# Expert weights loaded during the last attention batch, into places of their own, in an attention and mixture-of-experts layer on one core

## The chip, the core and the metric

The kernel runs on one core of a Trainium2 chip. The core has TensorE (PE, matmuls), VectorE (DVE), ScalarE (ACT), GpSimd (POOL) and SyncE (SP), which only issues DMAs here, and 16 DMA engines that all queues share. Each engine executes its own instructions in order; engines meet at semaphores. The metric is the device time of one execution in microseconds, the median of several runs.

## What is computed

Eight sequences of 512 tokens with 256 channels pass one pre-norm layer in float32: causal attention with 16 heads of 16 channels, then a mixture of 64 experts with the best 8 for every token.

```
x = x + attention(layernorm(x), w_attn, w_proj)
x = x + moe(layernorm(x))

# moe, m = 4096 tokens, E = 64, I = 96, CAP = 2*512*8//64 = 128 rows an expert
probs = softmax(x @ router_weight);  topw, topi = top_k(probs, 8);  topw /= topw.sum(-1)
xe    = the first CAP tokens of every expert, in token order      # the rest are dropped
h     = silu(xe @ gate_proj) * (xe @ up_proj)                     # 256 -> 96
ye    = h @ down_proj                                             # 96 -> 256
out   = scatter_add(ye * topw)
```

Attention's inputs are random, and the expert and router weights are eight times the usual draw. An expert has 0.295 MB of weights, all 64 together 18.9 MB.

## The kernel before

**Attention** is a software pipeline written out by hand. `walk` calls `body(i, rep)` for i from -1 to 10 (a loop on the chip for the middle batches, straight code at both ends), and body i holds pieces of several batches: scores of batch i, the second half of batch i-1's transposed scores and probabilities, normalization and q, k, v of batch i+1, and the output projection, second norm, router and ranks of batches i-2 and i-3. A body has eight steps p (two heads each) of five pieces f, and tables (`JOBS` for PE, `ACT_AT`, `DVE_AT`, `POOL_AT`) say which job stands behind which piece. `due` is the wait on a semaphore for a batch's count.

PE computes every score twice: once as rows (`max_fill`, L670), from which DVE takes row maxima (L845), and once transposed (`exp_fill`, L686), with the negative maxima as three added rows of `Qs`. These rows come by DMA: DVE splits the maxima of four heads (`nparts`), PE turns them, ACT copies them to `npT`, and SP writes them into `Qs` (`negmax_rows`, L321, three DMAs for each group g of four heads). `exp_fill` waits for group g's rows at the group's first head. In body i PE does the transposed scores of heads 8 to 15 of batch i-1 in steps 0 to 3 and those of heads 0 to 7 of batch i in steps 4 to 7; so group 1 (head 4) is needed at step 6. `value_part` (L701) is the product of probabilities and V. Then come `o` (transpose and division), `yT`, `proj`: DVE adds the input again (`xb`, loaded at L351) into `x2` (L776), and everything after it, the second norm, router logits, top 8, `table_d` rows and the ranks of tokens within experts (`first`), hangs on `x2`.

SP's order in a body is: `xa` of batch i+2, `xb` of batch i-2, the negmax rows of the batch before (group 3), the store of `table_d` of batch i-3, of `acc0` (x2) of batch i-2, negmax rows group 0, stores of the split q and k and reloads of them as stacks (`Ks`, `Qs`, L339; none for the last two bodies with scores), negmax rows groups 1 and 2, zeroes into `acc1`. SP's DMAs go out in this order through one queue. The last bodies hold only what is left: body 7 has batch 7's scores, body 8 their second half, body 9 projection, norm and router of batch 7, body 10 its ranks.

**The experts** start when attention's block has ended on all engines. POOL gathers an expert's 128 rows of `table_d` by an indirect DMA (`gather`, L979), six ahead (LEAD) in a ring of eight, and adds weighted results into one of two accumulators in DRAM by an indirect DMA with addition (`add`, L990), even experts into `acc0`, odd into `acc1`. An add waits until the add before it into the same accumulator has landed. PE turns the rows (L1117), multiplies by gate and up (L1130) and down (L1139); ACT and DVE do the activation and the weighting. SP loads gate, up and down weights (`wg`, `wu`, `wd`, three DMAs of 0.393 MB) in groups of four experts (GRP) into two halves of a ring: the first two groups at the stage's start, each later one as soon as its half is free. At the end SP reads both accumulators batch by batch into `ga` and `gb` (L953 to L957), two batches in flight, DVE adds them to `res` (L1069), ACT issues the stores.

Of the kernel before, what the change touches and what calls it, by code (L numbers as in the profile page):

```python
# [70 lines left out]
KB_OF_PART = ((0, 3), (1, 2))  # L71

# [27 lines left out]
def attention(nc, x, w_attn, w_proj, w_router, parts_d, acc0, acc1, table_d, first):  # L100
# [4 lines left out]
    with ExitStack() as ctx:  # L105
# [6 lines left out]
        wqkv = sb("wqkv", [P, CC, 3 * C])  # L112
        wp = sb("wp", [P, CC, C])
# [6 lines left out]
        xa = sb("xa", [P, TT, C])  # L120
        xb = sb("xb", [P, TT, C])
        xn = sb("xn", [P, TT, C])
        xnT = sb("xnT", [P, CC, T])
# [5 lines left out]
        part = [sb(f"part{n}", [P, 4, T], BF16) for n in range(3)]  # L129
        rest = sb("rest", [P, 2, T])  # L130
        Qs = [sb(f"Qs{n}", [P, H, T], BF16) for n in range(2)]
        Ks = [sb(f"Ks{n}", [P, H, T], BF16) for n in range(2)]
        Va = [sb(f"Va{n}", [P, TT, H, 2 * D]) for n in range(2)]
        junk = sb("junk", [P, MBANKS * T], BF16)
# [4 lines left out]
        pT = sb("pT", [P, 2 * GH, PW])  # L139
        oT = sb("oT", [P, NG, T])  # L140
# [172 lines left out]
        def _(sp):  # L313
            def body(i, rep):
# [551 lines left out]
def experts(nc, gate, up, down, acc, table_d, first, out):  # L866
    GRP = 4
    RING = 2 * GRP
    LEAD = 6
    with ExitStack() as ctx:  # L870
# [5 lines left out]

        spread = sb("spread", [P, CAP])
# [6 lines left out]
        wg = sb("wg", [P, 2, GRP, 2 * I])  # L884
        wu = sb("wu", [P, 2, GRP, 2 * I])
        wd = sb("wd", [I, 2, GRP, C])
# [7 lines left out]
        ga = sb("ga", [P, 2, 4, C])  # L894
        gb = sb("gb", [P, 2, 4, C])
        res = sb("res", [P, 2, 4, C])
# [12 lines left out]
        s_w = [sem(f"expert_weights_in{n}") for n in range(2)]  # L909
# [13 lines left out]
        s_in = [sem(f"sums_in{n}") for n in range(2)]  # L923
        s_res = sem("result_ready")
        s_out = [sem(f"result_stored{n}") for n in range(2)]

        block = ctx.enter_context(nc.Block())

        gate_v = gate.rearrange("(q e) (p j) i -> q p e (j i)", e=GRP, j=CC)
        up_v = up.rearrange("(q e) (p j) i -> q p e (j i)", e=GRP, j=CC)  # L930
        down_v = down.rearrange("(q e) i c -> q i e c", e=GRP)
# [4 lines left out]
        def _(sp):  # L936
            def load(q, n):
                sp.dma_start(wg[:, n, :, :], gate_v[q]).then_inc(s_w[n], 16)
                sp.dma_start(wu[:, n, :, :], up_v[q]).then_inc(s_w[n], 16)
                sp.dma_start(wd[:, n, :, :], down_v[q]).then_inc(s_w[n], 16)  # L940
# [257 lines left out]
```

## Time and profile before

| | us |
|---|---|
| runs, median (of three) | 860.55 |
| runs, lowest to highest | 857.82 to 861.89 |
| span of the profiled execution | 854.9 |
| experts' first instruction | 572.5 |
| first add, last add issued | 592.27, 810.66 |
| first read of the sums | 811.77 |

Over the span PE is busy 604.1 us (71%), DVE 502.9 (59%), ACT 363.6 (43%), POOL 350.8 (41%). Times below are microseconds from the span's start. A DMA row of SP is the issue, not the transfer. A bracket behind a row gives how long the engine was idle before it, and what ended that.

### The profile page before, as it was taken

The page shows a single profiled execution, that of the slowest core. Times are in us where ns is not written, and L with a number is a line of the kernel's source. Part 1 is how long each engine was busy: PE and PEld are TensorE (multiplying, and loading weights), DVE is VectorE, ACT ScalarE, POOL GpSimd, SP SyncE. Part 2 cuts the span into 40 slices and gives each one's busy share as a digit, 9 for nine tenths or more (in the row PEclk, how much of TensorE's full clock was granted, in tenths as well). Part 3 has the DMA queues.
Part 4 walks back from the last instruction along what each step waited for, and adds up shares of the span by engine and source line. Part 5 has one row for each costly group of instructions (what it writes and reads, how often), then busy time and mean ns, then how long its engine had stood idle before and what let it go on. Part 6 is the DMA issues. An engine that isn't in the chain of part 4 may idle for free. (4 is left out here: it accounts for less than half of the span.)

```text
span 854.9 us, 15073 instructions
## 1 busy us (share of the span) xinstructions
PE 604.1 (71%) x3810; PEld 361.6 (42%) x3810; DVE 502.9 (59%) x2127; ACT 363.6 (43%) x753; POOL 350.8 (41%) x537
## 2 busy tenths in 40 slices
PE   3388697897996996997996998515586566665400
PEld 1133244444544543544554454315475454454300
DVE  1486476676886885887896995762343333342322
ACT  2235474684684683684674776202121111111100
POOL 2523242252341341341341433005777676676700
PEclk9877799899998998998998999757777879878855
DMA  2657519329239149149167112125878777767489
GB/s 101 123 109 155 121 59 162 104 79 198 80 98 198 61 114 189 59 111 187 58 137 138 58 51 81 56 76 136 199 155 183 166 156 164 163 142 187 67 285 310
DMA packets 110493, 112.77 MB, mean 132 GB/s; under 512 B 6864, under 2 KB 108112, under 8 KB 110416
## 3 DMA queue, kind: packets, MB, share of 16 engines
q1 hardware_dynamic: 93088, 87.70, 43.1%
q0 software_dynamic: 12288, 18.88, 11.9%
q10 hardware_dynamic: 5040, 5.31, 1.8%
q8 instruction: 30, 0.49, 0.3%
q14 instruction: 47, 0.39, 0.2%
HBM read 72.42 MB, written 39.06 MB: 130 GB/s over the span
## 5 line engine op out<-in xcount | busy, mean ns | idle before, releaser
L845 DVE CUSTOM_DVE_ANT_0 junk<-ps_max,causal 128x512 bf16<-128x512 f32 (+3 forms) x512 | 226.5, 484 | 87.5 <-PE ps_max L670 83.7
L557 ACT ACTIVATE pT<-ps_exp 128x512 f32<-128x512 f32 x320 | 179.9, 593 | 110.7 <-PE ps_exp L686 109.3
L439 POOL TENSOR_SCALAR_AFFINE_SELECT pT<-pT 128x256 f32<-128x256 f32 (+1 forms) x320 | 117.4, 374 | 263.6 <-ACT pT L557 261.3
L686 PE MATMUL ps_exp<-Qs,Ks 99*128 99x512 bf16 (+3 forms) x512 | 127.4, 312 | 41.8 <-DMA Qs<-npT 40.6
L670 PE MATMUL ps_max<-Ks,Qs 96*128 96x512 bf16 (+3 forms) x512 | 129.9, 319 | 22.9 <-DMA Qs<-parts_d 11.5
L990 POOL DMA_INDIRECT acc_d<-ys,sidx x64 | 101.5, 1586 | 51.2 <-DVE gidx L1024 20.5
L701 PE MATMUL ps_pv<-pT,Va 128*32 128x512 f32 (+3 forms) x1024 | 100.7, 466 | 2.2 <-ACT oT L491 2.2
L670 PEld LDWEIGHTS ps_max<-Ks,Qs 96*128 96x128 bf16 x512 | 44.6, 101 | 125.7 <-DVE rowmax L845 47.1
L1117 PE MATMUL ps_x<-ident,xe 128*128 128x128 f32 x128 | 33.5, 351 | 76.7 <-DMA xe<-table_d,gidx 76.7
L1079 ACT ACTIVATE xeT<-ps_x 128x256 f32<-128x256 f32 x64 | 24.6, 384 | 144.1 <-PE ps_x L1117 144.1
L686 PEld LDWEIGHTS ps_exp<-Qs,Ks 99*128 99x128 bf16 x512 | 45.0, 100 | 73.1 <-issue 24.6
L979 POOL DMA_INDIRECT xe<-table_d,gidx x64 | 63.3, 989 | 22.0 <-issue 16.1
L1117 PEld LDWEIGHTS ps_x<-ident,xe 128*128 128x128 f32 x128 | 23.4, 206 | 94.2 <-DMA xe<-table_d,gidx 88.7
L1048 DVE TENSOR_SCALAR ys<-ps_y,wcol 128x256 f32<-128x256 f32 x64 | 31.0, 484 | 52.2 <-PE ps_y L1139 50.2
L588 PE MATMUL ps_job<-xnT,wqkv 128*128 128x512 f32 x128 | 60.8, 611 | 0.8 <-ACT xnT L505 0.8
L1044 DVE COPY sidx<-dst_idx 128x1 int32 (+1 forms) x64 | 9.7, 152 | 83.7 <-DMA acc_d<-ys,sidx 83.6
L1139 PE MATMUL ps_y<-wd,hT 96*128 96x256 f32 x128 | 49.8, 476 | 6.9 <-DVE hT L1035 4.6
L455 POOL TENSOR_TENSOR part<-rest,part 128x512 bf16<-128x512 f32 x32 | 37.0, 1157 | 39.6 <-ACT part L512 35.4
L1130 PE MATMUL ps_h<-xeT,wg 128*96 128x128 f32 x256 | 49.0, 325 | 0.0
L1130 PE MATMUL ps_h<-xeT,wu 128*96 128x128 f32 x256 | 48.0, 320 | 0.0
L823 DVE FIND_INDEX8 found<-count 128x8 uint32<-128x576 f32 x64 | 47.7, 750 | 0.0
L845 DVE DVE_READ_ACCUMULATOR2_ANT rowmax<- 128x1 f32 x512 | 41.8, 82 | 0.0
(103 smaller groups left out, 879.9 us busy)
## 6 DMA issues: line engine op xcount, KB each, us to landing
parts_d<-part SPq DMA_DIRECT2D x96, 128.0 KB
Ks<-parts_d SPq DMA_DIRECT2D x16, 384.0 KB, 5.5
Qs<-parts_d SPq DMA_DIRECT2D x16, 384.0 KB, 7.3
wg<-in_L_ffn_gate_proj_dram SPq DMA_DIRECT2D x16, 384.0 KB, 4.1
wu<-in_L_ffn_up_proj_dram SPq DMA_DIRECT2D x16, 384.0 KB, 5.6
wd<-in_L_ffn_down_proj_dram SPq DMA_DIRECT2D x16, 384.0 KB, 7.2
table_d<-row SPq DMA_DIRECT2D x8, 640.0 KB, 3.1
xa<-in_L_attn_x_dram SPq DMA_DIRECT2D x8, 512.0 KB, 12.6
```

The costliest lines, as they stand in the source:

```text
L439: pool.affine_select(out=diag, in_=diag, compare_op=ALU.is_ge, fill=0.0, base=0, pattern=[[0, blocks], [1, P]], channel_multiplier=-1)\
L557: act.activation(dst, src, ACT.Exp, scale=SCALE).then_inc(s_exp, 1)
L588: mm = pe.matmul(ps_job[:, :], wqkv[:, a, c:c + P], xnT[:, a, :], start=(a == 0), stop=(a == CC - 1))
L670: mm = pe.matmul(ps_max[n % MBANKS][:, at:at + w], Qs[par][0:KROWS, h, P * qb:P * qb + P], Ks[par][0:KROWS, h, 0:w], start=True, stop=True)
L686: mm = pe.matmul(ps_exp[n % 2][:, at:at + w], Ks[par][0:MROWS, h, P * kb:P * kb + P], Qs[par][0:MROWS, h, P * kb:T], start=True, stop=True)
L701: mm = pe.matmul(ps_pv[32 * j:32 * j + 32, P * kb:T], Va[par][:, kb, h, :], pT[:, h % (2 * GH), at:at + T - P * kb], start=(kb == 0), stop ...
L845: dve.tensor_tensor_reduce(junk[:, o:o + w], ps_max[n % MBANKS][:, at:at + w], causal[:, T - w:T], 1.0, 0.0, ALU.add, ALU.max, rowmax[:, q ...
L979: pool.indirect_dma_start(out=xe[:, k, :], out_offset=None, in_=table_d, in_offset=bass.IndirectOffsetOnAxis(ap=gidx[:, k:k + 1], axis=0))\
L990: pool.indirect_dma_start(out=acc[n], out_offset=bass.IndirectOffsetOnAxis(ap=sidx[:, k:k + 1], axis=0), in_=ys[:, k % 4, :], in_offset=No ...
L1117: mm = pe.transpose(ps_x[n][:, CAP * j:CAP * j + CAP], rows[:, j, :], ident[:, :])
L1130: mm = pe.matmul(ps_h[n][0:I, CAP * m:CAP * m + CAP], w[:, w_at[0], w_at[1], I * j:I * j + I], xeT[:, n, j, :], start=(j == 0), stop=(j == ...
L1139: pe.matmul(ps_y[n][:, 0:C], hT[:, n, :], wd[:, k // GRP, k % GRP, :], start=True, stop=True)\
```

## The change

The weights of all 64 experts get places of their own: 16 groups of 10,240 bytes in each partition, which lie over attention's tiles. Attention's tiles are declared in another order, so that those that are free early (`wqkv`, `xa`, `xn`, `xnT`, `part`, `rest`, `Qs0`, `Ks0`) lie lowest. SP loads groups 0 to 5 in body 7 and groups 6 to 15 in body 8, behind waits that say when the tiles under them are no longer read. The expert stage has no loads any more, and PE's expert loop is written out in full, with a wait on a semaphore of its own for each group. The final sums lie in the weights' room: SP reads all eight batches of `acc0` and then of `acc1` without waiting for sums, and DVE adds in place.

```diff
-def attention(nc, x, w_attn, w_proj, w_router, parts_d, acc0, acc1, table_d, first):
+def attention(nc, x, w_attn, w_proj, w_router, parts_d, acc0, acc1, table_d, first, load_group):
...
                 if on(0):
                     negmax_rows(i, rep % 2, 0)
+                if isinstance(i, int) and i == B - 1:
+
+                    sp.wait_ge(s_v_mm, 2 * B)
+                    sp.wait_ge(s_pst, PST * B)
+                    for q in range(3):
+                        load_group(sp, q)
+                    sp.wait_ge(s_sT, NF * (B - 1))
+                    for q in range(3, 6):
+                        load_group(sp, q)
...
                 if on(0):
                     sp.dma_start(acc1_v[i], zeros[:, :].unsqueeze(1).to_broadcast([P, TT, C])).then_inc(s_acc, 16)
+
+                if isinstance(i, int) and i == B:
+
+                    sp.wait_ge(s_sT, NF * B)
+                    sp.wait_ge(s_max, MAXIMA * B)
+                    sp.wait_ge(s_pv, NG * B)
+                    for q in range(6, NGRP - 1):
+                        load_group(sp, q)
+                    sp.wait_ge(s_o_mm, TT * B)
+                    load_group(sp, NGRP - 1)
...
-            load(0, 0)
-            load(1, 1)
-            with sp.Fori(1, E // RING) as r:
-                for n in range(2):
-
-                    sp.wait_ge(s_y_mm, r * RING + (GRP * (n + 1) - RING))
-                    load(r * 2 + n, n)
-
-            for n, (buf, s_added) in enumerate(((ga, s_sc[0]), (gb, s_sc[1]))):
-                sp.wait_ge(s_added, 16 * E // 2)
-                for b in range(2):
-                    sp.dma_start(buf[:, b, :, :], acc_v[n][b]).then_inc(s_in[b], 16)
-            for b in range(2, B):
-                sp.wait_ge(s_res, b - 1)
-                sp.dma_start(ga[:, b % 2, :, :], acc_v[0][b]).then_inc(s_in[b % 2], 16)
-                sp.dma_start(gb[:, b % 2, :, :], acc_v[1][b]).then_inc(s_in[b % 2], 16)
             for n in range(2):
-                sp.wait_ge(s_out[n], 16 * B // 2)
+                sp.wait_ge(s_sc[n], 16 * E // 2)
+                for b in range(B):
+                    sp.dma_start(sums[:, n, b, :, :], acc_v[n][b]).then_inc(s_in[b], 16)
+            sp.wait_ge(s_out, 16 * B)
...
             for b in range(B):
-                dve.wait_ge(s_in[b % 2], 32 * (b // 2 + 1))
-                if b >= 2:
-                    dve.wait_ge(s_out[b % 2], 16 * (b // 2))
-                dve.tensor_tensor(res[:, b % 2, :, :], ga[:, b % 2, :, :], gb[:, b % 2, :, :], ALU.add)\
+                dve.wait_ge(s_in[b], 32)
+                dve.tensor_tensor(sums[:, 0, b, :, :], sums[:, 0, b, :, :], sums[:, 1, b, :, :], ALU.add)\
                    .then_inc(s_res, 1)
...
+        base = nc.sbuf_base + -nc.sbuf_base % 32
+        s_w = [ctx.enter_context(nc.semaphore(f"expert_weights_in{q}")) for q in range(NGRP)]
...
+        def load_group(sp, q):
+            sp.dma_start(wg[q][:, :, :], gate_v[q]).then_inc(s_w[q], 16)
+            sp.dma_start(wu[q][:, :, :], up_v[q]).then_inc(s_w[q], 16)
+            sp.dma_start(wd[q][:, :, :], down_v[q]).then_inc(s_w[q], 16)
```

In body 7 SP's order before was, from the store of batch 5's x2 to the zeroes of batch 7 (`Qs<-npT` are negmax rows, groups 0, 1 and 2 of batch 7; a name in brackets is the semaphore waited for):

```order
L359 DMA acc_d<-x 128x4x256 [waits x2_ready]
L321 DMA Qs<-npT 1x4x512 [waits negmaxT_ready]
L321 DMA Qs<-npT 1x4x512 x2
L321 DMA Qs<-npT 1x4x512 [waits negmaxT_ready]
L321 DMA Qs<-npT 1x4x512 x2
L321 DMA Qs<-npT 1x4x512 [waits negmaxT_ready]
L321 DMA Qs<-npT 1x4x512 x2
L385 DMA acc_d<-zeros 128x4x256
```

Now the same stretch holds 18 weight DMAs between groups 0 and 1 (of the six weight groups the first and the fourth, which has a wait of its own, and the last DMA are shown; a number behind a weight's name only tells tiles apart):

```order
L324 DMA Qs<-npT 1x4x512 [waits negmaxT_ready]
L324 DMA Qs<-npT 1x4x512 x2
L1168 DMA wg_49<-in_L_ffn_gate_proj_dram 128x4x192 [waits parts_stored,v_in_psum]
L1169 DMA wu_65<-in_L_ffn_up_proj_dram 128x4x192
L1170 DMA wd_81<-in_L_ffn_down_proj_dram 96x4x256
...
L1168 DMA wg_52<-in_L_ffn_gate_proj_dram 128x4x192 [waits scoresT_in_psum]
...
L1170 DMA wd_86<-in_L_ffn_down_proj_dram 96x4x256
L324 DMA Qs<-npT 1x4x512 [waits negmaxT_ready]
L324 DMA Qs<-npT 1x4x512 x2
L324 DMA Qs<-npT 1x4x512 [waits negmaxT_ready]
```

So the rows of group 1, which the transposed scores of head 4 need, now stand behind 7.08 MB in SP's order, and those of group 2 behind the same.

In bodies 8 to 10 SP's order before was, from batch 6's x2 on:

```order
L359 DMA acc_d<-x 128x4x256 [waits x2_ready]
L351 DMA xb<-in_L_attn_x_dram 128x4x256 [waits x2_ready]
L356 DMA table_d<-row 128x4x320 [waits topk_steps]
L359 DMA acc_d<-x 128x4x256 [waits x2_ready]
L356 DMA table_d<-row 128x4x320 [waits topk_steps]
```

Now 30 weight DMAs stand ahead of `xb` of batch 7 (first and last weight group shown):

```order
L362 DMA acc_d<-x 128x4x256 [waits x2_ready]
L1168 DMA wg_55<-in_L_ffn_gate_proj_dram 128x4x192 [waits pv_in_psum,rowmax_ready,scoresT_in_psum]
L1169 DMA wu_71<-in_L_ffn_up_proj_dram 128x4x192
L1170 DMA wd_87<-in_L_ffn_down_proj_dram 96x4x256
...
L1168 DMA wg_64<-in_L_ffn_gate_proj_dram 128x4x192 [waits o_in_psum]
L1169 DMA wu_80<-in_L_ffn_up_proj_dram 128x4x192
L1170 DMA wd_96<-in_L_ffn_down_proj_dram 96x4x256
L354 DMA xb<-in_L_attn_x_dram 128x4x256 [waits x2_ready]
L359 DMA table_d<-row 128x4x320 [waits topk_steps]
L362 DMA acc_d<-x 128x4x256 [waits x2_ready]
L359 DMA table_d<-row 128x4x320 [waits topk_steps]
```

So `xb` moved from right behind batch 6's x2 to behind the wait for batch 7's last value product and 11.80 MB of weights.

## Rows read from the trace of the kernel before

**Rows 1.** The page's chain that ended last, by line.
```profile
DMA acc_d<-ys,sidx 13%; DMA xe<-table_d,gidx 5%; DMA gb<-acc_d 3%; PE ps_h L1130 2%; PE ps_y L1139 1%; PE ps_x L1117 1%; POOL acc_d L990 1%; DVE res L1069 1%; DVE ys L1048 0%; POOL xe L979 0%; DVE gidx L1024 0%; SPq L956 0%; DVE sidx L1044 0%; PE ps_idx L1107 0%; DVEq L1047 0%
```

**Rows 2.** Stretches: length, busy time (instructions) by engine, clock, DMA share, GB/s.
```profile
core 0: us, PE busy (x) PEld busy (x) DVE busy (x) ACT busy (x) POOL busy (x), PEclk, DMA share, GB/s
463.00:529.10 66.10, 62.59 (x500) 31.60 (x500) 53.47 (x226) 47.90 (x93) 25.91 (x64) 0.97 0.20 65
529.10:572.50 43.40, 18.13 (x96) 14.06 (x92) 30.59 (x107) 9.67 (x22) 1.27 (x2) 0.69 0.12 43
...
592.30:798.00 205.70, 134.03 (x711) 111.02 (x709) 73.78 (x354) 38.79 (x118) 148.47 (x115) 0.82 0.73 162
```

**Rows 3.** POOL, 592 to 798, by line: busy, mean ns, idle before.
```profile
L990 POOL DMA_INDIRECT acc_d<-ys,sidx x58 | 92.2, 1589 | 46.2 <-DVE gidx L1024 20.5 <-issue 13.7 <-DMA acc_d<-ys,sidx 10.4
L979 POOL DMA_INDIRECT xe<-table_d,gidx x57 | 56.3, 989 | 17.4 <-issue 14.3 <-DVE gidx L1024 2.4 <-DMA acc_d<-ys,sidx 0.6
```

**Rows 4.** POOL in order of time: start, duration, line, operation, idle before.
```profile
592.27 1.61 POOL L990 DMA_INDIRECT acc_d<-ys,sidx  x1 [6.46 <-DVE gidx L1024]
...
661.84 1.59 POOL L990 DMA_INDIRECT acc_d<-ys,sidx  x1 [2.50 <-DMA acc_d<-ys,sidx]
```

**Rows 5.** SP's issues in order of time (durations are issuing alone).
```profile
448.26 0.50 SPq L339 DMA_DIRECT2D Qs<-parts_d  x1
448.81 1.85 SPq L321 DMA_DIRECT2D Qs<-npT  x3
...
480.93 23.92 SPq L321 DMA_DIRECT2D Qs<-npT  x9
...
519.95 1.46 SPq L351 DMA_DIRECT2D xb<-in_L_attn_x_dram  x1
...
572.58 0.38 SPq L938 DMA_DIRECT2D wg<-in_L_ffn_gate_proj_dram  x1
...
651.68 0.37 SPq L938 DMA_DIRECT2D wg<-in_L_ffn_gate_proj_dram  x1
...
811.77 0.93 SPq L953 DMA_DIRECT2D ga<-acc_d  x2
```

**Rows 6.** VectorE in order of time: batch 7's x2.
```profile
542.64 0.69 DVE L776 TENSOR_TENSOR x<-ps_job,xb 128x512 f32<-128x512 f32 x1 [2.10 <-PE ps_job L615]
```

**Rows 7.** Short stretches, columns as in rows 2.
```profile
462.90:467.40 4.50, 4.46 (x21) 2.42 (x21) 0.78 (x4) 2.66 (x5) 0.70 (x2) 0.56 0.16 57
467.40:472.00 4.60, 4.60 (x37) 2.89 (x34) 3.03 (x13) 1.91 (x4) 0.86 (x3) 1.00 0.01 4
...
573.90:574.40 0.50, 0.00 (x0) 0.00 (x0) 0.15 (x1) 0.00 (x0) 0.24 (x1) 0.50 0.42 60
574.40:576.20 1.80, 0.66 (x2) 0.50 (x2) 0.89 (x9) 0.00 (x0) 0.00 (x0) 0.50 1.06 357
576.20:578.20 2.00, 0.00 (x0) 0.00 (x0) 0.21 (x4) 0.00 (x0) 1.13 (x1) 0.50 1.09 262
...
829.00:851.00 22.00, 0.00 (x0) 0.00 (x0) 6.13 (x6) 0.00 (x0) 0.00 (x0) 0.50 1.04 353
```

**Rows 8.** DMA landings (us) from 448.7, 577.07, 592.5; GB/s in fortieths, 816 to 855.
```profile
Qs<-parts_d SPq DMA_DIRECT2D x1, 128.0 KB, 14.0
...
xe<-table_d,gidx POOLq DMA_INDIRECT x1, 8.1
...
xe<-table_d,gidx POOLq DMA_INDIRECT x1, 3.0
...
GB/s 383 160 367 381 268 0 43 154 378 385 384 383 382 386 385 384 308 381 386 372 250 272 357 382 382 333 385 385 382 277 295 387 384 388 381 256 6 192 340 5
```

**Rows 9.** TensorE in order of time: end of a stall, scores, last value products.
```profile
462.94 0.61 PE L686 MATMUL ps_exp<-Qs,Ks 99*128 99x512 bf16 x1 [6.16 <-DMA Qs<-npT]
...
485.31 0.38 PE L686 MATMUL ps_exp<-Qs,Ks 99*128 99x256 bf16 x2
...
495.64 0.38 PE L686 MATMUL ps_exp<-Qs,Ks 99*128 99x512 bf16 x1
...
527.86 1.28 PE L701 MATMUL ps_pv<-pT,Va 128*32 128x384 f32 x16
```

More of the change, by code:

```diff
@@ L112, in attention @@
         wqkv = sb("wqkv", [P, CC, 3 * C])
+        xa = sb("xa", [P, TT, C])
+        xn = sb("xn", [P, TT, C])
+        xnT = sb("xnT", [P, CC, T])
+        part = [sb(f"part{n}", [P, 4, T], BF16) for n in range(3)]
+        rest = sb("rest", [P, 2, T])
+        QKs = [[sb(f"{m}s{n}", [P, H, T], BF16) for m in "QK"] for n in range(2)]
+        Qs, Ks = [q for q, _ in QKs], [k for _, k in QKs]
+        Va = [sb(f"Va{n}", [P, TT, H, 2 * D]) for n in range(2)]
+        junk = sb("junk", [P, MBANKS * T], BF16)
+        pT = sb("pT", [P, 2 * GH, PW])
+        oT = sb("oT", [P, NG, T])
         wp = sb("wp", [P, CC, C])
@@ L863, in _, with experts @@
             walk(dve, body)
-def experts(nc, gate, up, down, acc, table_d, first, out):
-    GRP = 4
+def experts(nc, acc, table_d, first, wg, wu, wd, s_w, out):
     RING = 2 * GRP
@@ L893, in experts @@
         ys = sb("ys", [P, 4, C])
[L894 to L896 removed]
+        sums = room[:, 0:2 * B * 4 * C].rearrange("p (n b t c) -> p n b t c", n=2, b=B, t=4)
         ps_idx = ctx.enter_context(nc.psum_tensor("ps_idx", [P, 512], F32))
@@ L922, in experts @@
         s_sc = [sem(f"added{n}") for n in range(2)]
-        s_in = [sem(f"sums_in{n}") for n in range(2)]
+        s_in = [sem(f"sums_in{b}") for b in range(B)]
         s_res = sem("result_ready")
-        s_out = [sem(f"result_stored{n}") for n in range(2)]
+        s_out = sem("result_stored")
         block = ctx.enter_context(nc.Block())
-        gate_v = gate.rearrange("(q e) (p j) i -> q p e (j i)", e=GRP, j=CC)
-        up_v = up.rearrange("(q e) (p j) i -> q p e (j i)", e=GRP, j=CC)
-        down_v = down.rearrange("(q e) i c -> q i e c", e=GRP)
         acc_v = [a[0:N, :].rearrange("(b t p) c -> b p t c", t=4, p=P) for a in acc]
@@ L1107, in _, with turn @@
             pe.matmul(ps_idx[:, 0:E], spread[:, :], pick[:, :], start=True, stop=True).then_inc(s_idx_mm, 1)
-            def turn(e, k, waited):
-                n = k % 2
-                pe.wait_ge(s_xe[k], waited)
-                if not (isinstance(e, int) and e < 2):
+            def turn(e):
+                n, k = e % 2, e % RING
+                pe.wait_ge(s_xe[k], 16 * (e // RING + 1))
+                if e >= 2:
                     pe.wait_ge(s_xT, e - 1)
@@ L1118, in turn, with gate_up @@
                 mm.then_inc(s_xT_mm, 1)
-            def gate_up(e, k, waited):
-                n, w_at = k % 2, (k // GRP, k % GRP)
-                if k % GRP == 0:
-                    pe.wait_ge(s_w[k // GRP], waited)
+            def gate_up(e):
+                n, q = e % 2, e // GRP
+                if e % GRP == 0:
+                    pe.wait_ge(s_w[q], 48)
                 pe.wait_ge(s_xT, e + 1)
-                if not (isinstance(e, int) and e < 2):
+                if e >= 2:
                     pe.wait_ge(s_hT, e - 1)
@@ L1166, in layer_kernel, with place @@
     table_d = nc.dram_tensor("table_d", [N, ROWW], F32, kind="Internal").ap()
-    with nc.sbuf_tensor("first_token", [P, HALF], F32) as first:
-        attention(nc, x, w_attn, w_proj, w_router, parts_d, acc[0], acc[1], table_d, first)
-        experts(nc, gate, up, down, acc, table_d, first, out)
+    gate_v = gate.rearrange("(q e) (p j) i -> q p e (j i)", e=GRP, j=CC)
+    up_v = up.rearrange("(q e) (p j) i -> q p e (j i)", e=GRP, j=CC)
+    down_v = down.rearrange("(q e) i c -> q i e c", e=GRP)
+    with ExitStack() as ctx:
+        first = ctx.enter_context(nc.sbuf_tensor("first_token", [P, HALF], F32))
+        base = nc.sbuf_base + -nc.sbuf_base % 32
+        s_w = [ctx.enter_context(nc.semaphore(f"expert_weights_in{q}")) for q in range(NGRP)]
+        def place(name, q, shape, at):
+            return nc.alloc_sbuf_tensor_at(f"{name}{q}", shape, F32, offset=base + q * GROUP_BYTES + at)
+        wg = [place("wg", q, [P, GRP, 2 * I], 0) for q in range(NGRP)]
+        wu = [place("wu", q, [P, GRP, 2 * I], GRP * 2 * I * 4) for q in range(NGRP)]
+        wd = [place("wd", q, [I, GRP, C], GRP * 4 * I * 4) for q in range(NGRP)]
+        def load_group(sp, q):
+            sp.dma_start(wg[q][:, :, :], gate_v[q]).then_inc(s_w[q], 16)
+            sp.dma_start(wu[q][:, :, :], up_v[q]).then_inc(s_w[q], 16)
+            sp.dma_start(wd[q][:, :, :], down_v[q]).then_inc(s_w[q], 16)
+        attention(nc, x, w_attn, w_proj, w_router, parts_d, acc[0], acc[1], table_d, first, load_group)
+        experts(nc, acc, table_d, first, wg, wu, wd, s_w, out)
 _INS = ["L0_attn_x", "L0_attn_w_attn", "L0_attn_w_proj", "L0_ffn_router_weight", "L0_ffn_gate_proj",
```

61 lines of the change are left out of this document (18 added, 43 removed).

## The prediction

> **What bounds the kernel now.** I read the chain that ended last first, then busy time by stage, then the timelines of POOL, SP and TensorE at the stage borders. The chain consists, for the expert stage, of the adds into the accumulators and the gathers [rows 1]. The stage table splits the span into the last attention stretch (463 to 529.1), the tail of the last batch (529.1 to 572.5), the start of the experts, the expert loop (592.3 to 798), the last six adds, and the final sums (816 to 855) [rows 2]. DMA engines are busy 0.73 of the loop, but only 0.20 and 0.12 of the two attention stretches. So there seems to be room for the weights earlier.
>
> In the expert loop POOL is the clock. A gather takes 0.989 us and an add 1.589 us of POOL, each 0.30 us behind its predecessor, which makes 3.18 us an expert; what it waits beyond that is in the idle of the adds, 46.2 us over 58 of them [rows 3]. Take off 6.46 us for the first add, which waits for the first expert [rows 4], and 58 x 0.30 = 17.4 us of issue gaps, and the gathers' own 17.4 us for 57 are just such gaps: 22.3 us remain. They come in lumps, one for each weight load. The load issued at 651.68 [rows 5] is followed by an add that starts after 2.50 us of idling, at 661.84, because an earlier add had not landed [rows 4].
>
> In the tail nothing is wide. The chain is serial: last probs x V product, oT, y, projection, sum with xb, norm, router, top 8, ranks. SP's queue is almost empty there, and xb of batch 7 was asked for at 519.95 [rows 5], long before VectorE uses it at 542.64 [rows 6].
>
> **The change part by part.** (Times are those of the profiled execution, span 854.9 us. The runs' median is 860.55, so 5.65 us lie around the span, and I carry the difference over.) All 48 weight DMAs leave the expert stage. 18 are issued in batch 7 after its first negmax rows, 30 in the body after it, ahead of xb of batch 7. A group of four experts is 3 x 0.393 = 1.18 MB, so 7.08 MB go first and 11.80 MB later.
>
> *How fast a group moves.* The first two loads of the expert stage run alone for a moment. Their gate and up parts (0.786 MB) move at 357 GB/s, and the down part, which fills 96 partitions, falls into the next stretch at 262 GB/s [rows 7]: 2.20 + 1.50 = 3.7 us a group. The ends are 3.08 us (all at 383 GB/s, the best single microseconds of the final sums [rows 8]) and 4.5 us (all at 262). I take 3.7, as it is read from these very transfers. Data start about 1.8 us after the first issue (572.58 [rows 5], 60 GB/s up to 574.40 [rows 7]).
>
> *Term a, batch 7.* SP issues the second set of negmax rows behind the 18 loads. They are 12 KB, but I expect them to land behind everything queued ahead. The trace has that case: rows issued from 448.81 behind 12 stacks [rows 5], the last stack landing 14.0 us after its issue at 448.26 [rows 8], and TensorE, after 6.16 us of idling, going on at 462.94, 0.7 us after that landing [rows 9]. In the new order loads start to be issued at 482.8, when the three rows of the first set are out (480.93 starts them [rows 5], 1.85 us for three). Groups 3 to 5 wait for batch 6's last transposed scores, which are there at 485.7 [rows 9], before SP is through with the first nine, so the stream has no gap. 482.8 + 1.8 + 6 x 3.7 + 0.7 = 507.5. TensorE needs the rows at 495.64 [rows 9], since a fourth of the heads starts there. Stall: 11.9 us. Behind it in TensorE's order are the rest of batch 7's scores, and ScalarE, VectorE and POOL live from those. After the 6.16 us stall above, the granted clock was 0.56 (mostly 1.2 GHz) for 4.5 us and 1.00 (2.4 GHz) after it [rows 7]; of about 2 us at half rate I charge 1.5. **a = 13.4** (9.7 to 18.2 for 3.08 and 4.5 us a group).
>
> *Term b, the tail.* Groups 6 to 14 wait for the last probs x V, over at 529.1 [rows 9], and group 15 for oT's transposes; both are there long before the queue has drained. Then SP issues xb. The issue itself is not the limit: 0.5 us a DMA against 1.2 us to move it. 529.2 + 1.8 + 10 x 3.7 + 1.4 (xb, 0.52 MB, near 370 GB/s) + 0.7 = 570.1. VectorE wants it at 542.64, so it waits 27.5 us, and behind that wait stands all of VectorE's order: x2, norm, ranks. Nothing fills it. The stores of the table and of x2 come behind xb in an empty queue and cost nothing new. **b = 27.5** (21.3 to 35.5).
>
> *Gains.* The loop's 22.3 us of late adds go, as no weight load is left in it; the floor of POOL stays. The first gather landed 8.1 us after its issue beside 2.36 MB of weights, where one beside no load took 3.0 [rows 8]; TensorE starts 5 us earlier, and the first add at 592.27 [rows 4] with it (between 3, if the seven gathers crowd one another, and 6.1, when POOL itself is through with them). Final sums: all 16 reads are issued at once from 811.77 [rows 5] instead of two batches at a time. 12.58 MB (8.39 in, 4.19 out) at the 353 GB/s of their long stretch [rows 7] are 35.6 us; 811.8 + 1.8 + 35.6 + 1 = 850.2 against 854.9: 4.7 us (0, if the reads keep the stores waiting, to 7 at 383 GB/s). Together **-32.0**.
>
> TensorE's expert loop, now written out, waits on constants where it waited on registers; it has 134 us of matmuls in 205.7 us [rows 2] and does not lead, so I take 0 (if that cover were gone, at most a fetch or two, 1 to 2 us). Places of tiles: 0.
>
> *Sum.* 13.4 + 27.5 - 32.0 = +8.9. 860.55 + 8.9 = 869.4, rounded to 869: slower by 1.0%.
>
> **The rivals.**
> *The weights move as fast as the bus does elsewhere (no change).* At 3.08 us a group the two stalls shrink by 16 x 0.62 = 9.9 us, the sum is -1.0 and the time 859.5. For it: gate and up parts at 357 are not far off. Against it: the down parts, measured at 262 with DMA engines fully busy.
> The Trainium skill, HBM Reference, section Specifications (TRN2), has a core that streams alone at about 425 GB/s. Estimate from that figure: 2.78 us a group, 16 x 0.92 = 14.7 us less, 854.7 us; no row here comes near it for reads into SBUF over a microsecond or more, so I leave little for it.
>
> *The late pieces pass the queue (faster).* If negmax rows and xb did not wait behind the loads, a and b would vanish: 860.55 - 32.0 = 828.5. Against it: the 14.0 us landing and the 6.16 us stall behind the stacks.
> The Trainium skill, DMA: Bandwidth & Descriptors, section Queues, rings and completion order, says that engines take descriptors in ring order while completion is not in order between DMAs that use different numbers of engines. By it four-row DMAs could finish ahead of the slowest engine of the loads, so a could be some us smaller; xb, on all engines, could not, and the trace's 0.7 us after the last stack speaks for in-order landing.
>
> *Slower loads.* SBUF and the accumulators' zeroes beside them, or all parts at the down parts' 262 GB/s: 16 x 0.8 = 12.8 us more, 882. For it: 262 GB/s held while the engines had gate parts queued behind.
>
> *The adds are late by themselves.* If half of the 22.3 us are adds that wait for adds with no load near, half stays: 881. Against it: between lumps adds run at the bare 0.30 us gap.
>
> **How the numbers follow.** Chances: the forecast 0.50, full-speed loads 0.24, pieces pass 0.09, slower loads 0.09, late adds 0.08. A measurement of this kernel tells some 0.5% (4.3 us) from no change. The forecast's own range, from term ends that offset each other in part, is 862 to 877; 0.04 of its 0.50 lie within 0.5%. Full-speed loads give 0.05 faster, 0.16 within, 0.03 slower. So faster 0.09 + 0.05 = 0.14, same 0.20, slower 0.66. The range leaves out the passing queue at its low end and, at the high end, slower loads with late adds together: 856 to 882.
>
> **What would show it.** Right: TensorE waiting some 12 us for negmax rows in batch 7 before the scores of head 4; VectorE waiting some 27 us for xb with DMA busy near 0.9 throughout; experts starting near 613 instead of 572.5; POOL's adds at the 0.30 us gap throughout, loop plus its start 27 us shorter; final sums near 38 us from the first read. Wrong: rows or xb landing while loads still move, a group in clearly under 3.4 us, late adds left in the loop, or instruction waits of TensorE in the written-out loop.

## The result and the profile after

The changed kernel takes 885.93 us (median of four, 879.83 to 890.65) against 859.18 us before (the three executions known ahead and one more, of 847.80); the ratio is 1.0329, 95% interval 1.0286 to 1.0373: slower by 3.3%. Ratios are taken over the fast executions alone, so they can differ a little from the ratio of two medians. I had said 869, in a range of 856 to 882. The direction was right, the size was not.

The profiled execution of the changed kernel has a span of 888.7 us against 854.9, so 33.8 us more. SP's issues show the two places that the change made [rows 5]:

```profile
487.33 1.81 SPq L324 DMA_DIRECT2D Qs<-npT  x3
489.26 0.39 SPq L1168 DMA_DIRECT2D wg<-in_L_ffn_gate_proj_dram  x1
...
510.80 17.36 SPq L324 DMA_DIRECT2D Qs<-npT  x6
...
552.57 0.38 SPq L1168 DMA_DIRECT2D wg<-in_L_ffn_gate_proj_dram  x1
...
597.09 1.26 SPq L354 DMA_DIRECT2D xb<-in_L_attn_x_dram  x1
598.39 1.76 SPq L359 DMA_DIRECT2D table_d<-row  x1
```

The first set of batch 7's negmax rows goes out at 487.33, where it went at 480.93 before. Then come 18 loads, the other rows from 510.80, and behind the value product 30 loads, from 552.57. `xb` is issued at 597.09, 45 us behind the first of them.

The engines that need these DMAs, TensorE and then VectorE in order of time (in brackets the idle time and what ended it), answer to [rows 9] and [rows 6]:

```profile
516.36 0.61 PE L708 MATMUL ps_exp<-Qs,Ks 99*128 99x512 bf16 x1 [14.15 <-DMA Qs<-npT]
```

```profile
606.80 0.69 DVE L798 TENSOR_TENSOR x<-ps_job,xb 128x512 f32<-128x512 f32 x1 [42.95 <-DMA xb<-in_L_attn_x_dram]
```

So both waits of the forecast are there. The stretches of the two streams and the expert loop, with the columns of [rows 2]:

```profile
491.20:512.00 20.80, 10.75 (x93) 5.08 (x85) 13.14 (x61) 10.14 (x20) 5.13 (x15) 0.83 1.11 291
...
554.40:601.50 47.10, 9.25 (x45) 6.92 (x44) 7.62 (x34) 3.24 (x8) 0.00 (x0) 0.59 1.10 246
...
653.80:849.60 195.80, 115.99 (x734) 90.94 (x732) 77.20 (x367) 39.72 (x121) 156.25 (x121) 0.96 0.55 90
```

The DMA engines are busy throughout both streams (share 1.10), and yet move only 291 and 246 GB/s. A group of 1.18 MB takes 4.05 and 4.80 us at these rates, not the 3.7 us that I had taken from the start of the expert stage [rows 7].

What was to be gained is there too. POOL from the first add to the end, by line, answers to [rows 3], its first add to [rows 4], and SP's first read of the sums to the last of [rows 5]:

```profile
L986 POOL DMA_INDIRECT acc_d<-ys,sidx x64 | 101.5, 1586 | 24.5 <-issue 18.6 <-DVE ys L1044 3.6 <-DVE gidx L1020 2.3
L975 POOL DMA_INDIRECT xe<-table_d,gidx x57 | 56.3, 988 | 17.4 <-DVE gidx L1020 10.7 <-issue 6.7
```

```profile
653.76 1.61 POOL L986 DMA_INDIRECT acc_d<-ys,sidx  x1 [2.27 <-DVE gidx L1020]
```

```profile
850.68 9.54 SPq L954 DMA_DIRECT2D weights_room<-acc_d  x9
```

The landing of an earlier add no longer stands among what ends the adds' idle time, and all 64 together idle 24.5 us, where 58 of them had 46.2.

| Stretch | before, us | after, us | difference | predicted |
|---|---|---|---|---|
| start to batch 7's first negmax rows | 480.93 | 487.33 | +6.4 | 0 |
| from there to the end of the last value products, 529.1 and 552.5 | 48.2 | 65.2 | +17.0 (a) | +13.4 |
| from there to batch 7's x2, 542.64 and 606.80 | 13.5 | 54.3 | +40.8 (b) | +27.5 |
| from x2 to the experts' start, 572.5 and 638.3 | 29.9 | 31.5 | +1.6 | 0 |
| experts' start to the first add | 19.8 | 15.5 | -4.3 | -5 |
| first add to the last add | 218.4 | 195.8 | -22.6 | -22.3 |
| first read of the sums to the end | 43.1 | 38.0 | -5.1 | -4.7 |

(The 1.1 us between the last add and the first read of the sums are left out; they are the same in both.) The three gains sum to 32.0 us, as forecast. The losses are 65.8 us, where I had 40.9.

### The profile page after: what moved, and what is told of

The parts are those of the page before. It is cut to its first block and busy times, and to the rows that moved or that the text cites. A ratio compares the mean times of both kernels' runs of the same rounds, so it can differ in the third digit from the quotient of the medians.

```text
span 888.7 us, 14912 instructions
## 1 busy us (share of the span) xinstructions
PE 592.4 (67%) x3810; PEld 342.7 (39%) x3810; DVE 503.7 (57%) x2127; ACT 364.1 (41%) x753; POOL 350.7 (39%) x537
## 2 busy tenths in 40 slices
DMA packets 110498, 112.85 MB, mean 127 GB/s; under 512 B 6864, under 2 KB 108112, under 8 KB 110416
## 5 line engine op out<-in xcount | busy, mean ns | idle before, releaser
L708 PE MATMUL ps_exp<-Qs,Ks 99*128 99x512 bf16 (+3 forms) x512 | 130.0, 317 | 58.2 <-DMA Qs<-npT 57.0
L692 PE MATMUL ps_max<-Ks,Qs 96*128 96x512 bf16 (+3 forms) x512 | 132.2, 324 | 22.4 <-DMA Qs<-parts_d 11.6
L986 POOL DMA_INDIRECT acc_d<-ys,sidx x64 | 101.5, 1586 | 24.5 <-issue 18.6
L723 PE MATMUL ps_pv<-pT,Va 128*32 128x512 f32 (+3 forms) x1024 | 103.0, 475 | 2.2 <-ACT oT L513 2.2
L692 PEld LDWEIGHTS ps_max<-Ks,Qs 96*128 96x128 bf16 x512 | 45.1, 102 | 129.6 <-issue 52.9
L975 POOL DMA_INDIRECT xe<-table_d,gidx x64 | 63.2, 988 | 22.0 <-DVE gidx L1020 13.5
L637 PE MATMUL ps_job<-wp,yT 128*128 128x256 f32 x128 | 33.9, 412 | 40.9 <-DVE x L798 40.9
L1111 PEld LDWEIGHTS ps_x<-ident,xe 128*128 128x128 f32 x128 | 20.8, 206 | 99.4 <-DMA xe<-table_d,gidx 98.5
L477 POOL TENSOR_TENSOR part<-rest,part 128x512 bf16<-128x512 f32 x32 | 36.9, 1156 | 39.8 <-ACT part L534 35.6
L443 POOL TENSOR_SCALAR ve<-mv 128x4 f32<-128x4 f32 x16 | 3.7, 228 | 104.1 <-DVE mv L771 104.1
L1133 PE MATMUL ps_y<-wd,hT 96*128 96x256 f32 x128 | 40.9, 402 | 2.9 <-DVE hT L1031 2.4
L637 PEld LDWEIGHTS ps_job<-wp,yT 128*128 128x128 f32 x128 | 25.2, 207 | 45.6 <-DVE x L798 41.4
## 6 DMA issues: line engine op xcount, KB each, us to landing
wd<-in_L_ffn_down_proj_dram SPq DMA_DIRECT2D x16, 384.0 KB, 10.2
```

The lines of the kernel that those rows point to most:

```text
L637: mm = pe.matmul(ps_job[:, C * (t % 2):C * (t % 2) + C], yT[:, a, P * t:P * t + P], wp[:, a, :], start=(a == 0), stop=(a == CC - 1))
L692: mm = pe.matmul(ps_max[n % MBANKS][:, at:at + w], Qs[par][0:KROWS, h, P * qb:P * qb + P], Ks[par][0:KROWS, h, 0:w], start=True, stop=True)
L708: mm = pe.matmul(ps_exp[n % 2][:, at:at + w], Ks[par][0:MROWS, h, P * kb:P * kb + P], Qs[par][0:MROWS, h, P * kb:T], start=True, stop=True)
L723: mm = pe.matmul(ps_pv[32 * j:32 * j + 32, P * kb:T], Va[par][:, kb, h, :], pT[:, h % (2 * GH), at:at + T - P * kb], start=(kb == 0), stop ...
L975: pool.indirect_dma_start(out=xe[:, k, :], out_offset=None, in_=table_d, in_offset=bass.IndirectOffsetOnAxis(ap=gidx[:, k:k + 1], axis=0))\
L986: pool.indirect_dma_start(out=acc[n], out_offset=bass.IndirectOffsetOnAxis(ap=sidx[:, k:k + 1], axis=0), in_=ys[:, k % 4, :], in_offset=No ...
```

## The experiments

Theory T: the two waits are the queue's. What SP issues behind a load lands when everything ahead of it has landed, and how long that is goes by the rate of the stream, which is lower than a lone group's because of the down parts over 96 partitions. Rivals: the waits have another cause (TensorE, memory places), or the streams are slow because of which weights, which places, or what else moves then.

**x1: `xb` of batch 7 ahead of the 30 loads.** The changed kernel with `xb` issued in body 8 and no longer in body 9 (`due` is the wait for batch 6's x2):

```diff
+                    due(sp, s_x2, 2, i - 2, 2)
+                    sp.dma_start(xb[:, :, :], x_v[i - 1]).then_inc(s_xb, 16)
                     sp.wait_ge(s_sT, NF * B)
```

> The changed kernel with one move: xb of the last batch is issued ahead of the 30 late weight DMAs. If SP's queue is what holds xb, VectorE's 43.0 us wait for xb goes to 0. Theory: the store of batch 6's table rows is still behind the loads, and the last batch's second norm on ScalarE waits for it, so the wait comes back there (at about 606 instead of 616 in the profile of the changed kernel): about 9 us faster than the changed kernel, near 877. Rival (xb alone is what is late): the whole 41 us come back, near 845. Rival (xb is slow for another reason than its place in the queue): the wait for xb stays, 886.

878.2 us (872.48 to 879.58), ratio to the kernel before 1.0278 (1.0158 to 1.0399). SP's issues and the longest of ScalarE's waits (in total, times, longest):

```profile
540.42 1.07 SPq L402 DMA_DIRECT2D xb<-in_L_attn_x_dram  x1
...
592.80 1.28 SPq L359 DMA_DIRECT2D table_d<-row  x1
```

```profile
ACT row L499 <- DMA table_d<-row: 41.8, 1, 41.8
```

VectorE's wait for `xb` is gone, but most of b isn't (b is the second loss in the table above). Batch 6's store of its table rows now stands behind the same loads, and ScalarE may not write batch 7's rows into that tile before it has landed. One late DMA was taken out of the queue, and the next one behind it set the end. The prediction had put this store down as costing nothing.

**x2: down weights over 128 partitions.** Same bytes, but spread over 128 partitions of three rows of 1 KB each, in place of 96 of four. TensorE then multiplies by down weights in another order than the experts', so the values are not the layer's; all work is there.

```diff
-    down_v = down.rearrange("(q e) i c -> q i e c", e=GRP)
+    down_v = down.rearrange("(q e) i c -> q (e i) c", e=GRP).rearrange("q (p k) c -> q p k c", k=3)
...
-            sp.dma_start(wd[q][:, :, :], down_v[q]).then_inc(s_w[q], 16)
+            sp.dma_start(wd[q][:, 0:3, :], down_v[q]).then_inc(s_w[q], 16)
```

> The changed kernel, with the down weights of a group loaded over 128 partitions instead of 96, the same bytes in the same number of 1 KB pieces; the experts' down weights are therefore not the reference's. Theory (the 96-partition loads slow the long stream): the late stream of 11.80 MB goes from 246 GB/s to about 350, 34 us instead of 47; the wait for xb from 43 to about 30 us, for the negmax rows from 14 to 10; about 17 us faster than the changed kernel, near 869. Rival (a long queue of weight loads runs at some 246 GB/s whatever its shape): no change, 886.

869.64 us (865.47 to 873.81), ratio 1.0194 (1.0026 to 1.0363). Both streams by stretch, and the two waits:

```profile
490.50:507.00 16.50, 11.22 (x96) 5.24 (x93) 13.60 (x63) 10.60 (x21) 5.59 (x16) 0.93 1.06 344
554.00:580.00 26.00, 8.50 (x38) 6.02 (x37) 7.25 (x33) 3.24 (x8) 0.00 (x0) 0.67 1.07 344
```

```profile
DVE x L798 <- DMA xb<-in_L_attn_x_dram: 27.4, 1, 27.4
...
PE ps_exp L708 <- DMA Qs<-npT: 10.1, 1, 10.1
```

The same 1.18 MB now take 3.43 us in either stream. With 3.43 in place of 3.7 the prediction's sums give a stall of 10.2 us in batch 7, and 10.1 was measured; for `xb` they give 24.8, and 27.4 was measured. So the streams were slow because of the down parts' shape, and the waits follow the rate.

The edit changed two things of that shape, though. The three rows of a partition follow one another in DRAM too, so they move as one piece of 3 KB: the whole trace has 106,402 DMA packets where the changed kernel has 110,498, which is 16 x (384 - 128) fewer. The expectation's "1 KB pieces" was wrong. Kept traces tell the two apart: x2 from 556 to 580, then the final sums' reads of the changed kernel (853 to 870, 128 partitions), then x3's down parts (577 to 590, 96 partitions):

```profile
DMA packets 8447, 8.30 MB, mean 346 GB/s; under 512 B 338, under 2 KB 7552, under 8 KB 8446
...
DMA packets 5928, 5.87 MB, mean 346 GB/s; under 512 B 192, under 2 KB 5928, under 8 KB 5928
...
DMA packets 3321, 3.24 MB, mean 249 GB/s; under 512 B 130, under 2 KB 3321, under 8 KB 3321
```

Pieces of 1 KB move at 346 GB/s over 128 partitions and at 249 over 96. So the partitions count, and small pieces alone don't explain the slow down parts. (The two rows read different tensors, so this is a comparison, not an experiment.)

**x3: each stream sorted by kind.** All gate and up parts of a stream first, then its down parts, in the original shape:

```diff
-                        load_group(sp, q)
+                        load_group(sp, q, (0, 1))
...
+                    for q in range(6):
+                        load_group(sp, q, (2,))
```

> The changed kernel with the loads of each of its two streams sorted by kind: all gate and up parts, then all down parts. Theory (down parts between the others slow those too): the first two thirds at about 355 GB/s, the down parts at 240: the late stream takes 22 + 16 = 38 us instead of 47, about 9 us off xb's wait, near 877. Rival (each part has its rate, whatever stands beside it): no change, 886.

880.44 us (two executions, 879.12 and 881.75), ratio 1.0321 (1.0171 to 1.0471). Gate and up parts alone, in the first stream and the second, then down parts alone:

```profile
488.50:500.00 11.50, 11.24 (x97) 5.29 (x94) 11.50 (x57) 10.64 (x21) 5.25 (x15) 1.00 1.06 320
```

```profile
553.00:575.00 22.00, 7.73 (x42) 5.73 (x41) 7.26 (x34) 3.13 (x8) 0.00 (x0) 0.74 1.04 318
580.00:590.00 10.00, 0.00 (x0) 0.00 (x0) 0.00 (x0) 0.00 (x0) 0.00 (x0) 0.50 1.12 253
```

Down parts run at 253 GB/s with nothing of another shape beside them, gate and up parts at about 320. A group is then 0.786 MB at 320 and 0.393 MB at 253, which is 2.46 + 1.55 = 4.0 us, against 4.05 and 4.80 in the two streams of the changed kernel. So mixing the shapes costs something on top in the second stream, where sorting took the wait for `xb` from 42.95 to 35.6 us; in the first it gained nothing (TensorE's wait was 15.2 us, against 14.15). The time fell less than I expected, and its interval overlaps that of the changed kernel.

The Trainium skill, SBUF — State Buffer, section "Door 1: The DMA port swizzle", says that a DMA's bandwidth goes by how many of SBUF's 16 ports its partitions reach. By its table partitions 0 to 95 fill eight ports and half fill the other eight. Estimate from that: a down part takes as long as a 128-partition part with as many bytes in each partition, 0.524 MB at x2's 344 GB/s, 1.52 us; x3 shows 1.55. For the mixed order the same estimate gives 2 x 1.14 + 1.52 = 3.8 us a group, and the trace has 4.05 and 4.80, so the trace decides there.

**x4: the other weights first.** Groups 10 to 15 in the first stream and 0 to 9 in the second. The places are exchanged with them, so that each stream fills the same places as before:

```diff
         def load_group(sp, q):
+            q = (q - 6) % NGRP
```

> The changed kernel with the groups exchanged: experts' groups 10 to 15 are loaded in the first stream, into the first six places, groups 0 to 9 in the late one. The first stream had 291 GB/s and the late one 246. If that hangs on which weights are read from DRAM, the first stream falls to about 246 (rows wait 17 us instead of 14) and the late one rises. Theory (it hangs on the place of the stream, not on the weights): both stay, 886.

885.87 us (two executions, 882.88 and 888.86), ratio 1.0385 (1.0224 to 1.0545).

```profile
488.80:510.80 22.00, 10.74 (x93) 5.08 (x85) 13.12 (x61) 10.12 (x20) 5.11 (x15) 0.80 1.09 268
557.30:600.00 42.70, 9.28 (x45) 6.80 (x44) 7.61 (x34) 3.24 (x8) 0.00 (x0) 0.61 1.11 269
```

The time is that of the changed kernel. The rates are not. (Each stretch here begins some 1.9 us behind its stream's first load.) A second trace of the unchanged order (v1, below) has, over stretches as long:

```profile
489.70:511.70 22.00, 10.77 (x93) 5.08 (x85) 13.15 (x61) 10.16 (x21) 5.15 (x15) 0.79 1.11 266
555.75:598.45 42.70, 9.17 (x45) 6.91 (x44) 7.60 (x34) 3.24 (x8) 0.00 (x0) 0.60 1.10 250
```

With x1's trace, whose groups are in the changed kernel's order, the first stream has had 291, 266 and 300, and TensorE's stall 14.15, 17.0 and 13.5 us: that stream varies by itself, and x4's 268 says nothing. The second stream has had 246, 250 and 250, and 269 lies outside that; VectorE's wait for `xb` is 39.0 us, against 42.95 and 41.7. So part of what makes the second stream slow seems to go with which weights it reads, against my theory. It is one trace, and why stays open; the places, which no run changed, stay untested.

**y2: the sums alone.** The kernel before, with the final sums read all at once, as in the change, and nothing else of it.

```diff
+                for b in range(B):
+                    sp.dma_start(sums[:, n, b, :, :], acc_v[n][b]).then_inc(s_in[b], 16)
...
-                dve.wait_ge(s_in[b % 2], 32 * (b // 2 + 1))
+                dve.wait_ge(s_in[b], 32)
```

> The kernel before with the final sums alone changed: all 16 reads issued at once. Theory (the profile of the changed kernel has 38.0 us from the first read to the end, the kernel before 43.1): 5 us faster, 0.6%. Rival (reads ahead of stores only shift the same transfers): no change.

851.71 us against 859.84 beside it, ratio 0.9937 (0.9896 to 0.9977). In its trace the first read is issued at 811.62 of a span of 849.7, so 38.1 us, as in the changed kernel; the part is worth what was said.

**The 6.4 us ahead of the first load.** The changed kernel's trace is late before any moved load is issued, which no step of the prediction has. Three runs took parts of the change alone into the kernel before: the order of attention's tiles (y1), TensorE's written-out expert loop (u1), and sixteen semaphores taken ahead of attention's (u2).

```diff
+        xa = sb("xa", [P, TT, C])
+        xn = sb("xn", [P, TT, C])
...
+        pT = sb("pT", [P, 2 * GH, PW])
+        oT = sb("oT", [P, NG, T])
```

> The kernel before, with attention's tiles declared in the changed kernel's order and nothing else. In the profiles of the changed kernel and its variants SP reached batch 7's second issue of negmax rows 4 to 6 us later than in the profile of the kernel before, ahead of every new instruction. If the tiles' places cost that: first negmax rows of batch 7 issued near 486 instead of 481, 0.6% slower. If it is the spread of single executions (runs of the kernel before lie between 844 and 868): no change, within 0.3%.

```diff
-            with pe.Fori(1, E // RING - 1) as r:
...
+            for e in range(E):
+                if e + 1 < E:
+                    turn(e + 1, (e + 1) % RING, 16 * ((e + 1) // RING + 1))
+                gate_up(e, e % RING, 48 * (e // RING + 1))
```

> The kernel before with TensorE's expert loop written out in full, nothing else changed. Asked here: why batch 7's first negmax rows are issued at 487.3 us in the changed kernel and at 480.9 in the one before, far ahead of the first moved load. Theory P (TensorE's longer program, by where its instructions lie and how they are fetched): the rows at 486 to 489 us, lead-in 6 us later, 0.5 to 0.8% slower than before. Theory S (the sixteen semaphores that are taken ahead of attention's): the rows at 480 to 481, no difference.

```diff
+            for q in range(16):
+                ctx.enter_context(nc.semaphore(f"kept_free{q}"))
```

> The kernel before with sixteen unused semaphores taken ahead of attention's, so that attention's have the numbers that they have in the changed kernel. Theory S: batch 7's first negmax rows at 486 to 489 us, 0.5 to 0.8% slower than before. Theory P: 480 to 481, no difference. If neither this run nor the written-out loop shows 486 or more, the cause is in what SP or the memory places changed and stays open.

SP's issue of batch 7's first negmax rows, u1 and then u2 (y1 has it at 480.41):

```profile
487.14 1.81 SPq L321 DMA_DIRECT2D Qs<-npT  x3
```

```profile
482.05 1.81 SPq L321 DMA_DIRECT2D Qs<-npT  x3
```

y1 took 862.11 us (12 executions) against 859.84 beside it. Its ratio, 0.9917 (0.985 to 0.9985), rests on three short executions, the shortest 843.69; I read no difference from it. u2 took 858.12 against 858.68, ratio 0.9948 (0.9895 to 1.0). u1's trace is as late as the changed kernel's, yet its ten executions have a median of 860.4 us against 858.68, ratio 1.0006 (0.9977 to 1.0035). The traced one was the longest of the ten, 867.69; the others took 856.53 to 862.89. So I asked whether the lead-in is late only where the execution is traced, with the changed kernel once more (v1, no edit):

> The changed kernel once more, for more executions beside the kernel before on one chip, and a second trace. Theory P1: the 6 us by which its profiled execution came late to batch 7's first rows belong to profiled executions of kernels with the written-out loop (the written-out loop alone was late in its trace, at 487.1 us, but 1.0006 of the time of before). Then the trace is late again (485 to 489 us), the traced execution is 4 to 8 us above the median of the others, and the median lies near 884. Theory P2: the late lead-in costs in every execution: the traced one lies within 2 us of the median, which is near 890.

```profile
485.85 1.81 SPq L324 DMA_DIRECT2D Qs<-npT  x3
```

883.79 us (six executions), ratio 1.026 (1.0198 to 1.0322). The traced one took 892.14, four others 880.38 to 884.17, and one 892.08. All eight traces of kernels with the written-out loop have the rows at 484.9 to 487.3, the four without at 480.4 to 482.1. So the late lead-in goes with the loop, and in u1, where it stands alone, it doesn't show in the time. That most executions without a trace have an early lead-in is inferred from their times, since only a traced one has the row; v1's 892.08 speaks against all of them having it. How a loop that TensorE executes later delays the bodies ahead of it stays open.

**z1: the loads spread.** If the queue is the cause, the same loads between the DMAs that are waited for should keep the gains and lose the stalls. Groups 0 and 1 stand behind the first negmax rows of batch 7, 2 and 3 behind the second, 4 and 5 behind batch 6's `xb`, 6 to 8 where the change begins its second stream, but behind batch 7's `xb`, and the others behind the stores of batch 6's table, batch 7's x2 and batch 7's table:

```diff
                     negmax_rows(i, rep % 2, 1)
+                if isinstance(i, int) and i == B - 1:
+                    load_group(sp, 2)
+                    sp.wait_ge(s_sT, NF * (B - 1))
+                    load_group(sp, 3)
...
                     sp.dma_start(table_v[i - 3], row[:, :, :]).then_inc(s_rowst, 16)
+                if isinstance(i, int) and i == B + 1:
+                    load_group(sp, 9)
...
                     sp.dma_start(acc0_v[i - 2], x2[:, :, :]).then_inc(s_x2st, 16)
+                if isinstance(i, int) and i == B + 1:
+                    for q in (10, 11, 12, 13):
+                        load_group(sp, q)
```

> The changed kernel with its 16 groups spread between the DMAs that are waited for: two behind the first negmax rows of batch 7, two behind the second, two behind xb of batch 6, xb of batch 7 early, three while the last scores and value products end, one behind batch 6's table rows, four behind batch 7's x2, two behind its table rows. Theory (both losses are places in SP's queue, the gains of 32 us are there): no wait for negmax rows or xb over 2 us, the experts start near where they did before, 828 us if attention's first seven batches take what they took before, 834 with the 5 us that the profiles of the changed kernels have on top there. Rival (weights in attention's tail cost it by sharing DMA engines, wherever they stand): waits of 10 us and more for xb, table rows or negmax rows appear elsewhere, 850 to 870.

829.99 us (828.41 to 834.38) against 859.84, ratio 0.9665 (0.9629 to 0.9701): 3.4% faster than before, with the same 48 loads in the same shapes. Batch 7's x2 no longer waits for `xb`, but for TensorE, as before [rows 6]:

```profile
551.82 0.69 DVE L811 TENSOR_TENSOR x<-ps_job,xb 128x512 f32<-128x512 f32 x1 [2.29 <-PE ps_job L650]
```

```profile
489.00:530.00 41.00, 37.79 (x301) 19.11 (x298) 34.68 (x151) 29.32 (x59) 15.88 (x40) 0.97 0.88 242
```

TensorE is busy 37.79 of these 41.00 us, with DMA engines busy 0.88 beside it. By its trace (span 832.5) the lead-in, up to batch 7's first negmax rows, is 5.7 us longer than before, the stretch from there to the experts' start 3.5 us longer, and the rest 31.6 us shorter. So the moved bytes and their rate cost at most these 3.5 us by themselves in that trace. What cost the time was that DMAs which an engine needed stood behind them.

## Why the prediction was wrong in size

*What bounds the kernel* held: the expert loop's late adds were the weight loads' doing, and all three gains came within 1 us of their terms. The rival that the adds are late by themselves falls with the -22.6 us.

*TensorE's written-out loop at 0 and the tiles' places at 0* held in the times (u1's ratio 1.0006, y1's medians), though not in the traces, where the loop goes with about 5 us in the lead-in. In the changed kernel's loop, from 653.8 to 849.6, TensorE idles for gathered rows (71.0 us) and for `hT` (2.4 us); no row shows a wait for instructions, so the 1 to 2 us that I allowed for a fetch are a guess that no run bears out.

*How a step behind the loads waits* held but for the last microsecond. In the first stream SP's loads go from 489.26 and TensorE goes on at 516.36, 27.1 us later, where I had 24.7. The last load ahead of the rows, then the last load ahead of `xb`, and `xb` (the last number is the time from issue to landing):

```profile
509.40 1.36 SPq L1170 DMA_DIRECT2D wd<-in_L_ffn_down_proj_dram  x1
...
wd<-in_L_ffn_down_proj_dram SPq DMA_DIRECT2D x1, 384.0 KB, 7.9
...
595.25 1.79 SPq L1170 DMA_DIRECT2D wd<-in_L_ffn_down_proj_dram  x1
...
wd<-in_L_ffn_down_proj_dram SPq DMA_DIRECT2D x1, 384.0 KB, 10.2
...
xb<-in_L_attn_x_dram SPq DMA_DIRECT2D x1, 512.0 KB, 9.7
```

`xb` landed at 606.79, 1.3 us behind the last load (605.45). The rows did not wait for theirs: it landed at 517.30, 0.9 us after TensorE had gone on, and four other traces (v1, x1, x2, x4) have 0.7 to 1.4 us. By the letter that is one of my signs of being wrong, "rows or xb landing while loads still move"; in size it is the end of one load out of 18. The rule of the Trainium skill that I had set against in-order landing, DMA: Bandwidth & Descriptors, section Queues, rings and completion order, says that completion is not in order between DMAs that use different numbers of engines. The trace agrees by these 0.9 us, and TensorE still stood 14.15 us for DMAs of 4 KB.

**The step that failed** is "How fast a group moves": 3.7 us, "as it is read from these very transfers". That was one group, the first into an empty queue, and its two stretches did not part the shapes: the first moves 0.64 MB, less than the 0.786 MB of gate and up parts, so the 262 GB/s of the second are a blend. The same trace, cut finer, has the first group's down part and then the second group's gate and up parts (POOL's gathers move beside both):

```profile
576.60:578.60 2.00, 0.00 (x0) 0.00 (x0) 0.00 (x0) 0.00 (x0) 1.25 (x1) 0.50 1.10 241
578.80:581.00 2.20, 0.00 (x0) 0.00 (x0) 0.00 (x0) 0.00 (x0) 1.72 (x2) 0.50 1.10 325
```

At 325 and 241 GB/s a group takes 2.42 + 1.63 = 4.05 us, which is what the first stream took; so most of that part could have been read before the change. The second stream took 4.80, and for the rest no row before the change speaks. My upper bound of 4.5, all parts at the down parts' rate, was exceeded by the second. The rival "Slower loads", 882 us, was the right mechanism, and I gave it 0.09.

By terms, the forecast was short by 65.8 - 40.9 = 24.9 us of the traces' 33.8:

- Group price: 6 x 0.35 + 10 x 1.10 = 13.1 us, about half.
- The rest of b, 2.3 us: it lies ahead of the last load's landing, 52.9 us behind the stream's first issue where 1.8 + 10 x 4.80 makes 49.8; `xb` itself took 0.8 us less behind it than I had. `xb` and batch 6's table store, 1.18 MB together, were issued 8.4 and 7.1 us before that landing and moved beside the last loads. That they are the cause is argued: no run leaves the store out.
- The rest of a, 1.5 us, for which the rows offer this: TensorE's granted clock stayed at its lower level (0.50, 1.2 GHz) longer after the 14.15 us stall than after the 6.16 us one [rows 7]. From there to the end of the last value products TensorE takes 36.1 us where it took 33.5, so 2.6 us more, and I had charged 1.5; that is 1.1 of the 1.5 missing. Two stretches behind the stall:

```profile
516.50:521.00 4.50, 4.50 (x18) 1.27 (x17) 1.60 (x8) 1.99 (x4) 0.70 (x2) 0.50 0.01 4
...
521.00:525.00 4.00, 4.00 (x37) 3.35 (x35) 1.95 (x12) 1.64 (x4) 0.70 (x2) 0.89 0.01 4
```

- From x2 to the experts' start, 1.6 us, of which 1.5 are the clock again. x2's second half waits for eight projection matmuls, before and after:

```profile
543.39 1.99 PE L615 MATMUL ps_job<-wp,yT 128*128 128x256 f32 x8 [0.88 <-DVE x L776]
...
607.55 3.52 PE L637 MATMUL ps_job<-wp,yT 128*128 128x256 f32 x8 [40.89 <-DVE x L798]
```

  The granted clock was 1.00 in the first (2.4 GHz) and 0.56 in the second, which follows 40.89 us of idling.
- The lead-in, 6.4 us, which is in the traces and, by u1, not in the typical time. Without it the traces differ by 27.4 us; the medians differ by 26.75 in the first comparison and by 22.65 in v1's.

Two small slips of the sums change nothing: the end of the final sums' term at 383 GB/s is 7.5 us, not 7, and of the 5.65 us "around the span" only about 2 lie around it (890.65 against 888.7 in the changed kernel); the others are the spread of executions.

"The stores of the table and of x2 come behind xb in an empty queue and cost nothing new" was wrong in a way that the total hid. x1 shows that batch 6's table store alone would have kept most of b.

*The weights move as fast as the bus does elsewhere*, 859.5 us, falls: the stream with all parts over 128 partitions moved 344 GB/s (x2), and with it the time was 869.64. The 425 GB/s that the Trainium skill, HBM Reference, section Specifications (TRN2), gives for a core that streams alone were not reached in any stream here. *The late pieces pass the queue*, 828.5, was the right price for the wrong mechanism: next to nothing passes, but where the pieces are issued ahead of the loads, z1 measured 829.99.

## What to carry to other kernels

Before a bulk load is put into a queue, list every DMA that the queue issues behind it until it has drained, with the time at which each is needed; x1 shows that taking out the first leaves the second, and z1 that the same loads put between them cost little. Price the queue by the rate of the same mix of shapes in a full queue: the first group into an empty one gave 3.7 us, the streams 4.05 and 4.80. Where a load fills 96 partitions, it is worth asking whether the layout can fill 128: with that, and pieces of 3 KB, 246 GB/s became 344.

## What I had not expected of the hardware

Loads over 96 partitions can slow their neighbours too: sorted, gate and up parts moved at about 320 GB/s and down parts at 253, which is 4.0 us a group or 295 GB/s; mixed, all parts together moved at 266 to 300 in the first stream and at 246 to 269 in the second, with the DMA engines busy throughout in either case. Why the second stream loses more stays open. And a change in TensorE's later program goes with a lead-in about 5 us later in traced executions, with no difference in the time of ten executions of that edit alone; a single traced span is not the kernel's time to better than that.
